# A fused scan block and expert layer on one core: second normalization's statistics by algebra, the token number written by GpSimd, the down weights halved later

## The diff under test

Three things are changed. GpSimd halves the down weights not before its first piece of the pipeline but right behind the inverse root of chunk 1's norm (in iteration -1). The token number is written into `row` by GpSimd, just before the scatter, and no longer by VectorE. The second normalization's statistics are no longer measured: the first one's output has mean 0 and variance v * r * r, with v the variance and r the inverse root of the first; GpSimd forms the second inverse root from these with four small operations, the two statistics pieces leave VectorE, and ScalarE scales without a bias.

```diff
--- before.py
+++ after.py
@@ -31,7 +31,7 @@
     pe_xlT=(34, 38), pe_logits=43, pe_counts=53, act_ss=21, act_xn=41, act_hT=(1, 3), act_gate=(4, 9, 13, 15), act_bc=24, act_dt=(26, 29, 32, 37),
     act_e=(30, 40), act_rounded=(33, 41), act_ln=45, act_c_tok=42, act_p_ss=27, act_x1n=29, act_hnT=(33, 36), act_ffn_gate=(38, 44, 46, 51, 54, 56),
     act_row=25, act_xlT=(33, 38), act_probs=49, act_base=50, dve_z=(5, 9, 13, 16), dve_x1=(21, 24), dve_gate=(38, 44, 47, 50, 53, 57),
-    dve_gate_up=(39, 45, 48, 51, 54, 58), dve_row=(12, 19), dve_r_stats=20, dve_r_aggr=20, dve_b_stats=28, dve_b_aggr=34, dve_logits=45,
+    dve_gate_up=(39, 45, 48, 51, 54, 58), dve_row=(12, 19), dve_r_stats=20, dve_r_aggr=20, dve_logits=45,
     dve_choice=50, dve_slot=58, pool_lost=(39, 44), pool_sum=(51, 56), pool_dt=(56, 57), pool_u=(56, 63), pool_x1x=42, pool_scatter=63,
     pool_a_rsqrt=24, pool_p_rsqrt=28, pool_r_rsqrt=25, pool_b_rsqrt=50, act_first_fold=5, act_save=3,
 )
@@ -154,9 +154,9 @@
             vv = {s: sb(f"vv_{s}", [P, NT]) for s in "aprb"}
             inv_sqrt = sb("inv_sqrt", [P, NT])
             rs = {s: sb(f"rs_{s}", [P, NT]) for s in "aprb"}
-            shift = {s: sb(f"shift_{s}", [P, NT]) for s in "rb"}
-            st = {s: sb(f"st_{s}", [P, NT, 6]) for s in "rb"}
-            mv = {s: sb(f"mv_{s}", [P, NT, 2]) for s in "rb"}
+            shift = {s: sb(f"shift_{s}", [P, NT]) for s in "r"}
+            st = {s: sb(f"st_{s}", [P, NT, 6]) for s in "r"}
+            mv = {s: sb(f"mv_{s}", [P, NT, 2]) for s in "r"}
             lg = sb("lg", [P, NT, NE])
             ohb = sb("ohb", [P, NT, NE], BF16)
             filled = sb("filled", [P, NE])
@@ -184,7 +184,7 @@
                 xa_loaded a_ss a_vv a_rs xn_ready a_ready a_free b_stored
                 sp_exp sp_w sp_m sp_c sp_l sp_s dt_ready u_ready ub_ready da_ready scan_done carry_saved ht_ready stt_done
                 xp_loaded p_ss p_vv p_rs x1n_ready x1x_ready f_tanh
-                r_stats r_aggr r_vv r_rs r_shift row_ready b_stats b_aggr b_vv b_rs b_shift
+                r_stats r_aggr r_vv r_rs r_shift row_ready b_vv b_rs
                 base_ready base_stored probs_ready rt_step over_ready token_moved scattered""".split()
             s = {n: sem(n) for n in names}
             p_ready = [sem(f"p_ready{i}") for i in range(2)]
@@ -366,16 +366,33 @@
                     pool.wait_ge(s[shifted], 2 * c + 1)
                     pool.tensor_tensor(shift[side][:, :], mv[side][:, :, 0], vv[side][:, :], ALU.mult).then_inc(s[shifted], 1)
 
+                def again(c):
+
+                    pool.wait_ge(s["r_rs"], c + 1)
+                    pool.sem_inc(passed_pool, 1)
+                    pool.tensor_tensor(vv["b"][:, :], rs["r"][:, :], rs["r"][:, :], ALU.mult).then_inc(s["b_vv"], 1)
+                    pool.wait_ge(s["b_vv"], 3 * c + 1)
+                    pool.tensor_tensor(vv["b"][:, :], vv["b"][:, :], mv["r"][:, :, 1], ALU.mult).then_inc(s["b_vv"], 1)
+                    pool.wait_ge(s["b_vv"], 3 * c + 2)
+                    pool.sem_inc(passed_pool, 1)
+                    pool.tensor_scalar(vv["b"][:, :], vv["b"][:, :], 1.0, LN_EPS, ALU.mult, ALU.add).then_inc(s["b_vv"], 1)
+                    pool.wait_ge(s["b_vv"], 3 * c + 3)
+                    pool.tensor_tensor(rs["b"][:, :], vv["b"][:, :], inv_sqrt[:, :], ALU.pow).then_inc(s["b_rs"], 1)
+
                 def side(i, par, n):
                     if on("norm", i) and n == at["pool_a_rsqrt"]:
                         rsqrt(ss["a"][:, :], 1.0 / D, RMS_EPS, "a", "a_ss", "a_vv", "a_rs", i + 2)
+                        if first(i, -1):
+                            pool.wait_ge(s["late_loaded"], 6 * 16)
+                            pool.tensor_scalar(w_fd_s[:, 0:FB - 1, :], w_fd_s[:, 0:FB - 1, :], 0.5, 1.0, ALU.mult, ALU.mult)
+                            pool.tensor_scalar(w_fd_s[0:FW[-1], FB - 1, :], w_fd_s[0:FW[-1], FB - 1, :], 0.5, 1.0,
+                                               ALU.mult, ALU.mult).then_inc(s["down_halved"], 1)
                     if on("route", i):
                         if n == at["pool_r_rsqrt"]:
                             rsqrt(mv["r"][:, :, 1], 1.0, LN_EPS, "r", "r_aggr", "r_vv", "r_rs", i - 2)
                             shifts("r", "r_rs", "r_shift", i - 2)
                         if n == at["pool_b_rsqrt"]:
-                            rsqrt(mv["b"][:, :, 1], 1.0, LN_EPS, "b", "b_aggr", "b_vv", "b_rs", i - 2)
-                            shifts("b", "b_rs", "b_shift", i - 2)
+                            again(i - 2)
                     if on("project", i):
                         c, q = i + 1, 1 - par
                         for half in range(2):
@@ -404,6 +421,9 @@
                         c = i - 2
                         pool.wait_ge(s["a_free"], a_count(i, "counts"))
                         pool.sem_inc(passed_pool, 1)
+                        pool.tensor_scalar(row_index[:, :, D + 1], token[:, :], 1.0, 0.0, ALU.mult, ALU.add).then_inc(s["token_moved"], 1)
+                        pool.wait_ge(s["token_moved"], 2 * c + 1)
+                        pool.sem_inc(passed_pool, 1)
                         pool.tensor_scalar(token[:, :], token[:, :], float(T), 1.0, ALU.add, ALU.mult).then_inc(s["token_moved"], 1)
                         pool.wait_ge(s["zeroed"], 16 * (S // T))
                         for t in range(NT):
@@ -414,9 +434,6 @@
                 pool.wait_ge(s["gates_loaded"], 2 * 16)
                 pool.wait_ge(s["started"], 1)
                 pool.tensor_scalar(w_in_s[:, :, :], w_in_s[:, :, :], 0.5, 1.0, ALU.mult, ALU.mult).then_inc(s["in_halved"], 1)
-                pool.wait_ge(s["late_loaded"], 6 * 16)
-                pool.tensor_scalar(w_fd_s[:, 0:FB - 1, :], w_fd_s[:, 0:FB - 1, :], 0.5, 1.0, ALU.mult, ALU.mult)
-                pool.tensor_scalar(w_fd_s[0:FW[-1], FB - 1, :], w_fd_s[0:FW[-1], FB - 1, :], 0.5, 1.0, ALU.mult, ALU.mult).then_inc(s["down_halved"], 1)
                 iterations(pool, iteration)
 
             @block.scalar
@@ -574,10 +591,9 @@
                         act.activation(probs, lg[:, :, :], ACT.Exp).then_inc(s["probs_ready"], 1)
                     if k == at["act_base"]:
                         act.wait_ge(s["b_rs"], c + 1)
-                        act.wait_ge(s["b_shift"], 2 * c + 2)
                         act.wait_ge(s["a_ready"], a_count(i, "logits"))
                         for t in range(NT):
-                            last = act.activation(base_out[:, t, :], row[:, t, 0:D], ACT.Identity, scale=rs["b"][:, t:t + 1], bias=shift["b"][:, t:t + 1])
+                            last = act.activation(base_out[:, t, :], row[:, t, 0:D], ACT.Copy, scale=rs["b"][:, t:t + 1])
                         last.then_inc(s["base_ready"], 1)
 
                 iterations(act, iteration)
@@ -701,17 +717,6 @@
                         dve.tensor_reduce(mx[:, :], logits, AX.X, ALU.max).then_inc(s["rt_step"], 1)
                         dve.wait_ge(s["rt_step"], 10 * c + 1)
                         dve.tensor_tensor(lg[:, :, :], logits, mx[:, :].unsqueeze(2).broadcast_to([P, NT, NE]), ALU.subtract).then_inc(s["rt_step"], 1)
-                    if k == at["dve_b_stats"]:
-                        dve.wait_ge(s["row_ready"], c + 1)
-                        for t in range(NT):
-                            last = dve.bn_stats(st["b"][:, t, :], row[:, t, 0:D])
-                        last.then_inc(s["b_stats"], 1)
-                    if k == at["dve_b_aggr"]:
-                        dve.wait_ge(s["b_stats"], c + 1)
-                        dve.sem_inc(passed_dve, 1)
-                        for t in range(NT):
-                            last = dve.bn_aggr(mv["b"][:, t, :], st["b"][:, t, :])
-                        last.then_inc(s["b_aggr"], 1)
                     if k == at["dve_choice"]:
 
                         dve.wait_ge(s["probs_ready"], c + 1)
@@ -725,9 +730,6 @@
                         dve.wait_ge(s["rt_step"], 10 * c + 5)
                         dve.tensor_reduce(wm[:, :], best, AX.X, ALU.max).then_inc(s["rt_step"], 1)
                         dve.tensor_tensor(row[:, :, D], inv_sm, pm[:, :], ALU.mult)
-                        if some(v := c):
-                            dve.wait_ge(s["token_moved"], v)
-                        dve.tensor_copy(row_index[:, :, D + 1], token[:, :])
                         dve.wait_ge(s["rt_step"], 10 * c + 6)
                         dve.tensor_tensor(ohb[:, :, :], best, wm[:, :].unsqueeze(2).broadcast_to([P, NT, NE]), ALU.is_equal).then_inc(s["a_free"], 1)
                     if k == at["dve_slot"]:
```

## The program it belongs to

```python
def _layernorm(x, axis=-1, eps=1e-05):
    m = jnp.mean(x, axis=axis, keepdims=True)
    v = jnp.var(x, axis=axis, keepdims=True)
    return (x - m) / jnp.sqrt(v + eps)

def _L0_attn_ref(x, norm1_w, in_proj_w, gate_proj_w, dt_w, dt_b, x_proj_w, A_log, Dp, out_proj_w, ...):
    residual = x
    h = rmsnorm(x, norm1_w)
    z = jnp.einsum('bld,ed->ble', h, in_proj_w)
    gate = jax.nn.sigmoid(jnp.einsum('bld,ed->ble', h, gate_proj_w))
    z = z * gate
    ssm_out = selective_scan(z, dt_w, dt_b, x_proj_w, A_log, Dp)
    x = residual + jnp.einsum('ble,de->bld', ssm_out, out_proj_w)
    hn = rmsnorm(x, ffn_norm_w)
    ff = jnp.einsum('blh,dh->bld', silu(hn @ ffn_gate) * (hn @ ffn_up), ffn_down_w)
    return x + ff

def _L0_ffn_ref(x, wg, w1, b1, w2, b2):
    gates = jax.nn.softmax(xt @ wg, axis=-1)
    expert_idx = jnp.argmax(gates, axis=-1)
    pos = ...                                  # place in the expert's queue
    keep = (pos < C)
    disp = scatter of xt * keep to expert_idx * C + pos
    h = relu(disp @ w1 + b1)
    eo = h @ w2 + b2
    return eo[slot] * gate_val                 # 0 for rows without a place

x = _layernorm(x + _L0_attn_ref(x, ...))
x = _layernorm(x + _L0_ffn_ref(x, ...))
```

## Baseline

| | before |
|---|---|
| time, median of 3 runs | 2951.83 us (2945.09 to 2955.55) |
| time of the profiled execution | 2938.98 us |
| its span in the trace | 2937.1 us |
| PE busy | 2372.4 us (81%) |
| DVE busy | 2451.3 us (83%) |
| ACT busy | 1528.9 us (52%) |
| POOL busy | 1877.8 us (64%) |
| granted TensorE clock | 0.901 |

### Its profile

The page is one execution under the profiler, slowest core; times in us unless marked ns, Lnnn a source line. Parts: engine busy times, 40 slices in busy tenths (PEclk is TensorE's granted clock), DMA queues, the critical chain, the costliest instruction groups (busy, mean ns, idle before and its releaser), DMA issues. The chain is left out here.

```text
span 2937.1 us, 38872 instructions
## 1 busy us (share of the span) xinstructions
PE 2372.4 (81%) x10912; PEld 1555.1 (53%) x10912; DVE 2451.3 (83%) x3466; ACT 1528.9 (52%) x2779; POOL 1877.8 (64%) x1519
## 2 busy tenths in 40 slices
PE   4568797969797979797979797979797778699997
PEld 1245454536454646454645464546464545588886
DVE  0599999999999999999998999899999993366565
ACT  2565565646565556455555655565655431555552
POOL 0786968685868586858685868586868751223232
PEclk9768898989898989898989998989898789799998
DMA  4301010101010101010101110111101010322220
GB/s 144 107 30 58 16 58 30 59 30 58 29 59 30 59 29 59 30 59 29 59 29 52 36 55 33 52 35 54 57 28 53 29 51 15 97 80 86 91 73 31
DMA packets 84886, 151.92 MB, mean 52 GB/s; under 512 B 8876, under 2 KB 60402, under 8 KB 84672
## 3 DMA queue, kind: packets, MB, share of 16 engines
q1 hardware_dynamic: 78528, 132.83, 13.8%
q0 software_dynamic: 6144, 16.56, 1.6%
HBM read 115.38 MB, written 34.34 MB: 51 GB/s over the span
## 5 line engine op out<-in xcount | busy, mean ns | idle before, releaser
L347 POOL TENSOR_TENSOR ub<-u,b_all 128x512 f32<-128x512 f32 x1024 | 1279.1, 1278 | 215.8 <-DVE h L624 215.0
L624 DVE TENSOR_TENSOR_SCAN h<-dA,carry,ub 128x512 f32<-128x512 f32 x1024 | 1301.2, 1273 | 83.6 <-POOL ub L347 66.8
L761 PE MATMUL hB<-cst,h 128*128 128x128 f32 x4096 | 698.6, 308 | 356.0 <-DVE h L624 258.6
L437 ACT ACTIVATE dA<-dt,A 128x512 f32<-128x512 f32 x1024 | 693.4, 686 | 556.3 <-DVE h L624 529.6
L761 PEld LDWEIGHTS hB<-cst,h 128*128 128x128 f32 x4096 | 520.5, 156 | 710.3 <-issue 391.8
L607 DVE SCALAR_TENSOR_TENSOR acc<-hB,c_tok,acc 128x512 f32<-128x512 f32 x960 | 698.5, 728 | 70.1 <-PE hB L761 66.9
L767 PE MATMUL aB<-z,w_dt_s 128*128 128x512 f32 x512 | 244.8, 602 | 19.3 <-ACT u L506 18.7
L1169 POOL DMA_INDIRECT out<-y,rows x64 | 73.1, 1143 | 264.4 <-DVE y L1133 249.7
L767 PE MATMUL pB<-hnT,w_fg_s 128*128 128x512 f32 (+1 forms) x384 | 211.2, 677 | 27.3 <-DVE gu L665 26.6
L767 PE MATMUL pB<-w_fd_s,gu 128*128 128x256 f32 (+1 forms) x768 | 199.7, 391 | 0.1
L767 PE MATMUL pB<-hnT,w_fu_s 128*128 128x512 f32 (+1 forms) x384 | 195.3, 633 | 0.0
(11 more groups left out here) (145 smaller groups left out, 3527.2 us busy)
## 6 DMA issues: line engine op xcount, KB each, us to landing
b_all<-b_scratch SPq DMA_DIRECT2D x128, 512.0 KB, 3.9
b_all<-in_w SPq DMA_DIRECT2D x16, 1024.0 KB, 7.3
slots_dram<-row SPq DMA_DIRECT2D x16, 520.0 KB, 7.2
rows<-slots_dram SPq DMA_DIRECT2D x16, 520.0 KB, 3.7
xa<-in_x SPq DMA_DIRECT2D x16, 512.0 KB, 3.8
xp<-in_x SPq DMA_DIRECT2D x16, 512.0 KB, 6.7
out<-xlT SPq DMA_DIRECT2D x16, 512.0 KB, 3.3
w_dt_s<-in_w_dt SPq DMA_DIRECT2D x1, 1024.0 KB, 7.5
```

What stands on the lines that cost most here:

```text
L347: pool.tensor_tensor(ub[n % 2][:, d, :], u[par][:, d, :], b_all[:, n % 8, :], ALU.mult).then_inc(s["ub_ready"], 1)
L437: act.activation(dA[dA_bank(k)][:, :], dt[par][:, db, :], ACT.Exp, scale=A[:, db, n:n + 1]).then_inc(s["da_ready"], 1)
L624: dve.tensor_tensor_scan(h[n % 2][:, db, :], dA[dA_bank(k)][:, :], ub[n % 2][:, db, :], carry[:, k:k + 1], ALU.mult, ALU.add).then_inc(s[" ...
L761: last = pe.matmul(to[:, k * rows:(k + 1) * rows], tile, ident[0:rows, 0:rows], start=True, stop=True, is_transpose=True)
```

## Timing with the edit

The kernel now needs 1.4% less time.

The changed kernel took 2906.34 us (median of 4 runs, 2898.08 to 2911.16), against 2948.46 us for the kernel before measured beside it: a ratio of 0.9856, 95% interval 0.9819 to 0.9893, 42 us less.

The account below looks back on a forecast made before the run. The prediction took VectorE, with its in-order queue, to set the pace in the sixteen scanned chunks. It summed 2951.8 - 30 (scans) - 11 (start) = about 2911 us, 8 times in 10 between 2893 and 2934 us.

Parts of the forecast that it names:

- 30 us in the scans: Scanned chunks: three quarters of the 40 us taken off VectorE stays as saving, 30 us.
- 0.92 for faster: Whole kernel: chance 0.92 that the time falls by over 0.3%; within 0.3% 0.05, slower 0.03.
- The start, expected at 11 us: Before the first scan: chunk 0's norm no longer follows the down weights' halving, so it comes 11 us earlier.
- VectorE's removed work, expected at 40 us in 14 chunks: Scanned chunks: second statistics, aggregates and token cast leave VectorE, about 2.9 us in each of 14 chunks, 40 us.
- A quarter of it back as waits for TensorE's transposes: VectorE's folds: transposes end no earlier, so part of the 40 us returns as waits; three quarters, 30 us, is kept.
- TensorE's clock, named as the way to a slower kernel: Scanned chunks: denser work lowers the clock by 2%, stretching matmuls about 2.5 us per chunk, 40 us over 16; slower: 0.03.
- The slower outcome that the prediction named, about 2962 us: Whole kernel: matmuls stretched by a lower clock plus longer waits at chunk borders give about 2962 us; slower: 0.03.
- some 11 us of longer waits at chunk borders: Chunk borders: longer waits join the 40 us of stretched matmuls in reaching about 2962 us; no separate size stated.

Follow-up runs that it names:

- the algebra alone: The kernel before with only the second normalization's statistics derived from the first's, off VectorE, and no bias on ScalarE: 2930.97 us, ratio 0.9945.

## Looking back

### Why the prediction was right, and where a step of it missed

The prediction said 2911 us, from 11 us at the start and 30 us in the scans, and 0.92 for faster. Measured were 2906.34 us. The main cause of the 42 us: a chunk, from its first scan to the next one's, takes 2.2 us less (145.8 to 143.6 us, where no border between loop turns adds its 2.9 us) because 2.7 us of time left VectorE, which sets the pace, and the first scan starts 13.3 us earlier. In the traces these are 32.9 us from the first scan to the last (chunks 2 to 14: 1916.9 to 1884.8 us) and 13.3 us; 5.2 us were lost behind the scans. Of the 32.1 us in chunks 2 to 14 about 29 us are the shorter period, and 3 us are that one chunk less was held up by a drop of TensorE's clock.

**The start, expected at 11 us: right.** Chunk 0's norm no longer waits behind the down weights' load. It began at 10.72 us instead of 22.24 us, and the first scan at 91.0 us instead of 104.3 us. 11.5 us are the norm's; most of the other 1.8 us is that the first product with the input weights fell into the full clock (4 matmuls in 1.98 us instead of 3.75 us). With the halving alone moved the first scan came 13.5 us earlier, and the time fell by 0.31% (0.19 to 0.44%). The first scan came between 102.1 and 106.2 us in all six traces with the halving ahead of the norm, and between 90.7 and 91.0 us in all four with it behind, so the 13.3 us of this pair may be 11 to 15 us.

**VectorE's removed work, expected at 40 us in 14 chunks: right.** It was 35.6 us in 13 chunks, 2.7 us each. The two halves are of different kinds. The statistics and aggregates are work: 1.5 us per chunk. The cast of 512 numbers was a wait. With the same write at the same place in a form that reads one operand from PSUM it took 155 ns instead of 1297 ns; and in the trace before, a cast that began at 1364.70 us ended at 1365.94 us, where GpSimd's operation of 2.35 us from 1363.57 us ended too:

```profile
1363.57 2.35 POOL L394 TENSOR_TENSOR u<-dt,z 128x1024 f32<-128x1024 f32 x1
...
1364.70 1.24 DVE L730 CAST row<-token 128x4 uint32<-128x4 f32 x1
```

So it was in each of the chunks 2 to 14: the cast ended 0.03 us behind such an operation of GpSimd. Behind the last scans, with GpSimd idle, the same cast took 0.16 us. By the Trainium skill (GPSIMD Engine Reference, Key points) GpSimd shares its SBUF interfaces with VectorE, with contention from VectorE instructions in a 2-port performance mode or with two SBUF inputs, and by VectorE: DVE Perf Modes (Mode 2×_2P) that mode belongs to tensor_copy and tensor_scalar from SBUF to SBUF. The trace agrees: the copy was held up, the write with a PSUM operand wasn't.

The cast also hid something. In each chunk VectorE's fold of step 43 (its sum over the transposed scan results; steps are counted from 0) waits for TensorE. In the kernel before it waited 1.2 to 2.4 us in 11 of the chunks 2 to 14, and in 10 of these that wait and the cast behind it took 3.2 to 3.3 us together (4.4 us in the last one): VectorE met GpSimd at the same place however late the fold had come. Without the cast the wait counts: with the token write moved alone, the period from a chunk's first scan to the next chunk's was 143.9 us where the wait was 1.2 us and 145.1 us where it was 2.3 us.

**A quarter of it back as waits for TensorE's transposes: the size was near, the mechanism was wrong.** Of 2.7 us per chunk 0.5 us came back, a fifth. But the folds' waits for the transposes fell, from 66.9 to 59.6 us. What rose was the scans' wait for ScalarE's `dA`, from 15.6 to 26.2 us: two new waits of 0.2 and 0.6 us, 65 and 73 us into each chunk, behind the places of the removed statistics. With the algebra alone it rose to 26.9 us, with the statistics kept in the changed kernel it stayed at 15.1 us: the time that VectorE spent on statistics had been time in which ScalarE caught up. So the algebra alone shortened the period by only 0.6 us, and in the changed kernel by 0.3 us over the same kernel with the statistics kept.

**TensorE's clock, named as the way to a slower kernel: it was there, with the other sign.** The prediction feared that denser work would lower the clock. The mean granted clock rose instead, from 0.901 to 0.906. In this kernel the clock falls at a pause. 83 to 88 us into each chunk TensorE waits 1.5 to 1.6 us and then 1.0 to 1.8 us for VectorE. Between the end of the first of these pauses and 0.4 us behind the second its clock falls to 1.2 GHz, for 3.4, 6.8 or 13.7 us. In the long case the router's 16 matmuls take 3.42 us instead of 1.85 us, the next fold, that of step 43, waits 3.9 us, and the chunk takes 3 us more.

Long waits in chunks 2 to 14, one trace each: 2 in the kernel before, 4 with the halving alone, 2 with the algebra alone, 7 and 9 with the token written alone by GpSimd or by VectorE in the other form, 8 in the changed kernel with the statistics kept, 1 in the changed kernel. That is most of why the token write alone brought nothing clear (ratio 0.9995, 0.998 to 1.001) although it took 1.9 us off the shortest period, and why putting the statistics back cost 23 us although the period grew by only 0.3 us. With 16 transposes per chunk repeated around the pauses, the clock's drop at this place and the waits at that fold were gone altogether: the kernel before then took 2901.60 us and the changed one 2870.55 us. Their profiled executions differ by 22.5 us: 11.3 us less at the start, 16.8 us less in the scans and 5.6 us more behind them. So the change is worth about 17 us in the scans once this drop is gone, half of the 32.9 us in the traces without repeated transposes. Part of that is that the cast waited less there, 689 ns in the mean, so that 26.3 us left VectorE in chunks 2 to 14 instead of 35.6 us.

**Luck.** That the total came within 5 us of the forecast is in part luck. The number of long drops stood in no term of the sum. It was 1 of 13 in the changed kernel's trace and 8 of 13 in that of the same kernel with the statistics kept, whose shortest period is only 0.3 us longer; that kernel took 2929.37 us. The slower outcome that the prediction named, about 2962 us, also rested on some 11 us of longer waits at chunk borders, for which no row was given; they rose by 1.6 us in chunks 2 to 14.

**Not in the sum: the part behind the scans, 5.2 us longer.** 2.9 us of it lie before the last scatter; there four matmuls of the feed-forward gate ran at the lower clock, 3.78 us instead of 1.98 us:

```profile
2408.64 3.78 PE L769 MATMUL pB<-hnT,w_fg_s 128*128 128x512 f32 x4 [0.78 <-ACT hnT L566]
```

That part varied between 518.2 and 531.1 us over the traces of all kernels, so it isn't put down to the change.

What stays open: why the long drop comes in most chunks of one kernel and in few of another. In the kernel with the token write moved, a chunk with the long drop and one with the short drop had the same pauses (1.58 and 1.8 us at 83 and 86 us). How often it comes in the timed executions can't be counted, since each kernel has one trace. The mean granted clock of these executions only points to it: 0.893 to 0.899 with either of the two token writes of 0.2 us alone, 0.895 to 0.904 in the kernel before, 0.900 to 0.906 in the changed one. The repeated transposes both shorten the pauses (to 0.7 and 1.0 us) and give TensorE more to do, and they were tried at steps 38 to 41 only, so it isn't shown which of these counts. And a longer drop, of mostly 13.7 to 23.9 us from about 128 to 135 us into a chunk on, came in each of these kernels, with and without the repeated transposes; what it costs was not tried.

### What to carry to other kernels

- Where the engine that sets the pace loses work, look for what it will wait on next, engine by engine: here 2.7 us less per chunk on VectorE gave 2.2 us, and the waits that grew were for ScalarE's input, not for the late transposes that stood first in the list.
- A tiny instruction with a mean far above its neighbours of the same shape (1297 ns against 160 ns for 128x4) is a wait in disguise; see whether its end coincides with another engine's.
- Before trimming the busiest engine, see whether periods come in steps (143.9, 147.0 us): such a step can be worth more than the trimming. Here 16 repeated matmuls per chunk around a pause took 1.4% off the kernel before, as much as the whole change.

### What the runs showed of the hardware

- At two pauses of TensorE of 1.5 to 1.6 and 1.0 to 1.8 us, 3.0 us apart, its clock fell to half for 3.4 to 13.7 us, in every chunk. With 16 more matmuls around them, which left pauses of 0.7 and 1.0 us, the drop at that place was gone (a drop of 3.4 us came 93 us into 3 to 6 of 13 chunks instead), and the mean granted clock rose from 0.901 to 0.920 in the kernel before.
- A VectorE copy from SBUF to SBUF of 4 numbers per partition took up to 2.1 us while GpSimd ran elementwise operations of 2.3 to 2.4 us, ended 0.03 us behind them, and took 0.16 us while GpSimd was idle. The same write with one operand in PSUM took 0.155 us beside a busy GpSimd.
- The border between two loop turns made the period of a chunk about 2.9 us longer (145.8 and 148.7 us before, 143.6 and 146.6 us after); VectorE waited 2.6 to 3.1 us there before the next scan. Its waits at the last four folds of a chunk and the first scan of the next came to 28.6 to 30.4 us over 13 chunks in all the kernels.
